# Self-attention: part of the softmax denominators summed by accumulating DMA chains, loops written out, score slots redistributed

**Profiler page.** One profiled execution on the slowest core, in us unless ns is written; L12 is line 12 of the kernel. 1 busy time (PEld: TensorE's weight loads), 2 busy tenths in 40 slices (PEclk: granted clock), 3 DMA queues, 4 the chain that ended last, 5 costly groups with the idle time before them and its releaser, 6 DMA issues. The chain is left out here.

```text
span 3504.4 us, 50814 instructions
## 1 busy us (share of the span) xinstructions
PE 3152.3 (90%) x16278; PEld 1803.4 (51%) x16278; DVE 2221.6 (63%) x4046; ACT 1609.8 (46%) x2933; POOL 1784.0 (51%) x605
## 2 busy tenths in 40 slices
PE   7997999999999999999999998696499994888578
PEld 6875444444444444444444443575255553666433
DVE  4334787777777777777877873463366663666423
ACT  2221466666666656666666666221045451222211
POOL 0001587878788778878787878000200002444255
PEclk9997899999999999999999999798699996999679
DMA  4546202112103020030211000597544444432531
GB/s 178 183 156 189 49 16 47 38 25 61 25 17 69 22 65 21 18 70 16 52 34 25 13 7 4 183 263 178 147 111 123 122 125 144 148 145 108 202 95 34
DMA packets 176929, 309.06 MB, mean 88 GB/s; under 512 B 30571, under 2 KB 58155, under 8 KB 173485
## 3 DMA queue, kind: packets, MB, share of 16 engines
q1 hardware_dynamic: 171014, 295.73, 29.2%
q0 software_dynamic: 5696, 10.52, 1.0%
HBM read 187.47 MB, written 126.04 MB: 89 GB/s over the span
## 5 line engine op out<-in xcount | busy, mean ns | idle before, releaser
L617 DVE TENSOR_REDUCE part_max<-ps_s 128x1 f32<-128x512 f32 x2048 | 1268.7, 680 | 310.0 <-PE ps_s L523 310.0
L504 POOL TENSOR_TENSOR added<-added,probs 128x2048 f32<-128x2048 f32 x288 | 1319.9, 4583 | 87.5 <-ACT probs L708 60.6
L708 ACT ACTIVATE probs<-ps_st 128x512 f32<-128x512 f32 x2048 | 1083.3, 600 | 584.1 <-PE ps_st L542 574.4
L542 PE MATMUL ps_st<-q_stack,k_stack 98*128 98x512 f32 x2048 | 861.2, 426 | 11.9 <-ACT probs L708 6.0
L523 PE MATMUL ps_s<-k_stack,q_stack 96*128 96x512 f32 x2048 | 837.8, 425 | 26.1 <-POOL max_parts L493 20.6
L542 PEld LDWEIGHTS ps_st<-q_stack,k_stack 98*128 98x128 f32 x2048 | 387.4, 190 | 517.5 <-ACT probs L708 316.8
L553 PE MATMUL ps_pv<-probs,v_sb 128*32 128x512 f32 x4096 | 548.1, 607 | 0.0
L523 PEld LDWEIGHTS ps_s<-k_stack,q_stack 96*128 96x128 f32 x2048 | 396.2, 194 | 194.6 <-DVE part_max L617 119.9
L504 POOL TENSOR_TENSOR added<-probs 128x2048 f32<-128x2048 f32 x32 | 146.5, 4579 | 303.6 <-ACT probs L708 303.6
L642 DVE RECIPROCAL ps_d<-ps_d 128x128 f32<-128x128 f32 x128 | 121.3, 952 | 109.6 <-PE ps_d L566 103.0
L1585 POOL MEMSET e_bias_rows<- 128x1024 f32 x1 | 1.0, 953 | 369.9 <-POOLq L46 369.9
(11 more groups left out here) (268 smaller groups left out, 3648.6 us busy)
## 6 DMA issues: line engine op xcount, KB each, us to landing
xq_stack<-q_parts SPq DMA_DIRECT2D x66, 384.0 KB
q_stack<-q_hi SPq DMA_DIRECT2D x64, 256.0 KB
k_stack<-k_hi SPq DMA_DIRECT2D x64, 256.0 KB
q_parts<-q_h_out SPq DMA_DIRECT2D x64, 256.0 KB, 4.9
x_in<-in_x_rows SPq DMA_DIRECT2D x8, 1024.0 KB
q_hi<-qk_h_out SPq DMA_DIRECT2D x8, 1024.0 KB
q_lo<-qk_l_out SPq DMA_DIRECT2D x8, 1024.0 KB, 6.4
k_hi<-qk_h_out SPq DMA_DIRECT2D x8, 1024.0 KB, 4.3
```

The lines of the kernel that those rows point to most:

```text
L504: pool.tensor_tensor(added[:, w % 2], left, probs[:, k % RING], ALU.add).then_inc(added_up, 1)
L542: pe.matmul(ps_st[:, n % BANKS], k_stack[:, w // BPB, j, k * P:(k + 1) * P], q_stack[:, w % 4, j], start=True, stop=True).then_inc(item_do ...
L617: dve.tensor_reduce(part_max[:, s:s + 1], ps_s[:, (w * SLOTS + s) % BANKS], AX.X, ALU.max)\
L708: act.activation(probs[:, k % RING, j], ps_st[:, n % BANKS], ACT.Exp, scale=SCALE).then_inc(item_used, 1)
```

**Timings so far.**

| what | before |
|---|---|
| median time, three runs | 3503.73 us |
| profiled execution: its time, its span | 3506.53 us, 3504.4 us |
| TensorE matmul busy, 400 to 900 us | 498.63 us of 500 (2779 matmuls) |
| the same, 900 to 1400 us (holds the loop's end) | 492.76 us of 500 (2707) |
| the same, 1400 to 1900 us | 498.11 us of 500 (2767) |
| granted TensorE clock in these three | 1.00, 0.99, 1.00 |
| one GpSimd addition of a 128x2048 tile (L504) | 4.58 us, 288 + 32 of them |
| GpSimd busy, 1400 to 1900 us | 406.61 us |
| DMA share and rate, 1400 to 1900 us | 0.16, 36 GB/s |
| denominator sums in the steps (L559) | 166.6 us busy, 1280 matmuls |

**Computes.**

```python
qkv = (x @ w_qkv.T).reshape(b, s, 3, H, hd)
...
scores = jnp.einsum('bhid,bhjd->bhij', q, k_blk) * scale
block_max = scores.max(axis=-1)
exp_s = jnp.exp(scores - block_max[..., None])
...
# out = sum over keys of exp_s * v, divided by the sum over keys of exp_s
```

**Modification.** Six of the 16 tiles of a unit are now summed by DMA in SBUF, in two chains: tile 1 is added into tile 2 and that into tile 3, and likewise 6 into 7 into 8. The last tile of each chain is summed by TensorE in steps 8 and 14 instead of the five direct sums. GpSimd adds the other ten tiles and issues the four transfers between its additions. The sum of its result moves to step 3 of the next unit, and VectorE's inversions with it. ScalarE waits for the links before it writes those ring buffers again. The slots of the first half change from 3, 2, 3, 4, 4, 4, 4 to 4, 4, 4, 4, 3, 3, 2. The loop of the two middle turns is written out on all engines.

```diff
-    SLOTS_AT = [3, 2, 3, 4, 4, 4, 4, 4, 5, 5, 5, 5, 4, 4, 0, 0]
+    SLOTS_AT = [4, 4, 4, 4, 3, 3, 2, 4, 5, 5, 5, 5, 4, 4, 0, 0]
...
-    ADDED = [0, 1, 2, 4, 5, 7, 8, 10, 11, 12, 13]
-    DIRECT = [k for k in range(KT) if k not in ADDED]
+    ADDED = [0, 4, 5, 9, 10, 11, 12, 13, 14, 15]
+    CHAINS = [(1, 2, 3), (6, 7, 8)]
+    TOTALS_AT = {8: 0, 14: 1}
+    LATE = 3
...
+        FREED = SLOTS_OF[LATE + 1][1]
...
-                with sp.Fori(0, TURNS - 1) as i:
+                for i in range(TURNS - 1):
...
+                def link(i, w, c, n):
+                    k = CHAINS[c][n + 1]
+                    pool.wait_ge(pv_done, at(i, w, KT, k + 1))
+                    if n:
+                        pool.wait_ge(chain_summed[c], at(i, w, 32, 16 * n))
+                    pool.dma_start(probs[:, k % RING].rearrange("p j q -> p (j q)"),
+                                   probs[:, (k - 1) % RING].rearrange("p j q -> p (j q)"),
+                                   accum_op=ALU.add).then_inc(chain_summed[c], 16)
...
+                        link(i, w, 0, 0)
+                        add(i, w, 0)
+                        add(i, w, 1)
+                        link(i, w, 0, 1)
+                        link(i, w, 1, 0)
+                        add(i, w, 2)
+                        add(i, w, 3)
+                        link(i, w, 1, 1)
+                        for n in range(4, ADDS):
+                            add(i, w, n)
...
-                    if k in DIRECT:
-                        if k == DIRECT[0] and not begins(i, w):
+                    if k in TOTALS_AT:
+                        c = TOTALS_AT[k]
+                        if c == 0 and not begins(i, w):
                             pe.wait_ge(normalized, at(i, w, 1, 0))
+                        pe.wait_ge(chain_summed[c], at(i, w, 32, 32))
                         for j in range(HEADS):
-                            mm = pe.matmul(ps_d[j * HD:(j + 1) * HD], ones[:], probs[:, k % RING, j],
-                                           start=(k == DIRECT[0]), stop=False)
+                            mm = pe.matmul(ps_d[j * HD:(j + 1) * HD], ones[:], probs[:, CHAINS[c][-1] % RING, j],
+                                           start=(c == 0), stop=False)
...
-                        added_totals(i, w)
+                            if k == LATE and not begins(i, w):
+                                added_totals(*unit_before(i, w))
...
-                                if not begins(i, w) and s < EARLY + TPB:
-                                    invert(*ended, s - EARLY)
+                                if not begins(i, w) and FREED <= s < FREED + TPB:
+                                    invert(*ended, s - FREED)
...
+                        for c, chain in enumerate(CHAINS):
+                            if old % KT in chain[:-1]:
+                                links = chain.index(old % KT) + 1
+                                act.wait_ge(chain_summed[c], at(i, w, 32, 16 * links - (0 if old >= 0 else 32)))
+                            if old % KT == chain[-1]:
+                                done = next(t for t, n in TOTALS_AT.items() if n == c)
+                                act.wait_ge(pv_done, at(i, w, KT, done + 1 - (0 if old >= 0 else KT)))
```

More of the change, by code:

```diff
@@ L380, in self_attention @@
         pv_done, dens_done, added_up = sem("pv_done"), sem("dens_done"), sem("added_up")
+        chain_summed = [sem(f"chain_summed{c}") for c in range(2)]
         raw_done, inverted, normalized = sem("raw_done"), sem("inverted"), sem("normalized")
@@ L390, in after, with unit_before @@
             return (i + 1, 0) if w == UPB - 1 else (i, w + 1)
+        def unit_before(i, w):
+            return (i, w - 1) if w else (i - 1, UPB - 1)
         def begins(i, w):
@@ L493, in _, with add @@
                 pool.memset(max_parts[:].bitcast(F32), 0.0).then_inc(ones_set, 1)
+                def add(i, w, n):
+                    k = ADDED[n + 1]
+                    if n == 0 and not (isinstance(i, int) and i == 0 and w < 2):
+                        pool.wait_ge(dens_done, at(i, w, 1, -1))
+                    pool.wait_ge(item_used, items(i, w, item(i, w, k, HEADS - 1) + 1))
+                    if n:
+                        pool.wait_ge(added_up, at(i, w, ADDS, n))
+                    left = added[:, w % 2] if n else probs[:, ADDED[0] % RING]
+                    pool.tensor_tensor(added[:, w % 2], left, probs[:, k % RING], ALU.add).then_inc(added_up, 1)
@@ L506, in _ @@
+                        add(i, w, 0)
[7 more added lines that the diff above has]
+                            add(i, w, n)
                 body(0)
-                with pool.Fori(1, TURNS - 1) as i:
+                for i in range(1, TURNS - 1):
                     body(i)
@@ L592, in body @@
                             weighted_values(i, w, k)
-                        added_totals(i, w)
+                            if k == LATE and not begins(i, w):
+                                added_totals(*unit_before(i, w))
+                    if last:
+                        added_totals(i, UPB - 1)
                 pe.wait_ge(ones_set, 3)
@@ L608, in _ @@
                 body(0, False)
-                with pe.Fori(1, TURNS - 1) as i:
+                for i in range(1, TURNS - 1):
                     body(i, False)
@@ L655, in body @@
                         two = after(*one)
-                        ended = (i, w - 1) if w else (i - 1, UPB - 1)
+                        ended = unit_before(i, w)
                         if exists(*one):
                             for s in range(EARLY, SLOTS):
-                                if not begins(i, w) and s < EARLY + TPB:
-                                    invert(*ended, s - EARLY)
+                                if not begins(i, w) and FREED <= s < FREED + TPB:
+                                    invert(*ended, s - FREED)
                                 slot_max(*one, s)
-                                if not begins(i, w) and s == EARLY + TPB - 1:
+                                if not begins(i, w) and s == FREED + TPB - 1:
                                     normalize(*ended)
@@ L686, in _ @@
                 body(0, False)
-                with dve.Fori(1, TURNS - 1) as i:
+                for i in range(1, TURNS - 1):
                     body(i, False)
@@ L701, in exponentials @@
                         old = k - RING
-                        if old % KT >= ADDED[0]:
-                            before = at(i, w, ADDS, adds_by(old) if old >= 0 else adds_by(KT + old) - ADDS)
-                            act.wait_ge(added_up, before)
+                        if old % KT in ADDED:
+                            act.wait_ge(added_up, at(i, w, ADDS, adds_by(old) if old >= 0 else adds_by(KT + old) - ADDS))
+                        for c, chain in enumerate(CHAINS):
[5 more added lines that the diff above has]
+                                act.wait_ge(pv_done, at(i, w, KT, done + 1 - (0 if old >= 0 else KT)))
                     for j in range(HEADS):
@@ L733, in _ @@
                 body(0, False)
-                with act.Fori(1, TURNS - 1) as i:
+                for i in range(1, TURNS - 1):
                     body(i, False)
```

**After the run.** Faster: a run takes 1.5% less time than it did.

| what | before | after |
|---|---|---|
| median time, four runs each | 3502.25 us | 3449.48 us (3447.99 to 3451.24) |
| ratio, 95% interval | | 0.985 (0.9833 to 0.9867) |
| span of the profiled execution | 3504.4 us | 3446.9 us |
| usual unit of the self-attention | 56.4 us in the loop, 56.2 outside | 54.1 us |
| first matmul of the stage behind it | at 2212.77 us | at 2156.05 us |

The kernel is 52.8 us faster. The first matmul of the next stage comes 56.7 us earlier in the profiled execution, nearly all of the 57.5 us between the spans, so the rest of this document is about that one stage. The medians are less far apart because the profiled execution of the kernel before, 3506.5 us, was 4.3 us slower than the median.

The account below looks back on a forecast made before the run. TensorE, 98 to 99% busy, was taken to bound the self-attention: 3504 - 84 (sums) - 11 (loop jump) = 3409 us, plus some 5 us for small new waits; predicted 3415 us, range 3398 to 3530 us.

Parts of the forecast that it names:

- 0.87 us a sum over 32 units: Self-attention on TensorE: five direct denominator sums a unit become two; three removed at 0.87 us in 32 units save 84 us.
- The loops: Self-attention loop's end: writing loops out removes the jump, a 4.60 us TensorE stop and slower matmuls behind it, saving 11 us.
- The transfers: Four accumulating 1 MB transfers a unit, issued by GpSimd between its 4.58 us additions; the first chain is the tight place.
- the tight link: First chain's second link: issued about 21.6 us into the unit, needed at about 28.6, leaving 7 us for issue and transfer.
- the way to slower: Link of 11 us or more: TensorE stops some 4 us every unit, then half pace, 8 us a unit, 3665 us; slower 0.21.
- GpSimd's additions keep up: GpSimd in a self-attention unit: nine additions take 41 us of 54, so it keeps up.
- some 5 us for small new waits: Allowance of some 5 us for small new waits, added to the 3409 us left after the removed sums and loop jump.

**Why the prediction was right in direction and too high in its gain.**

The forecast was 3415 us and 3449.5 us were measured: some 88 us of gain forecast, 53 us found. The main cause of the gain: TensorE bounds the self-attention stage, and three of its five denominator sums in each unit are gone. With three sums put back into each unit the kernel took 3528.9 us instead of 3449.5, 79.5 us more, and the usual unit grew from 54.13 to 56.70 us, 0.86 us a sum. The forecast was 84 us from 0.87 us a sum over 32 units; this step held.

The loops: the forecast was 11 us for the jump at the loop's end, a 4.6 us stop and slow matmuls behind it. Written out alone in the kernel before, they gave 16 us (3486.0 against 3502.0). By its trace the stage shortened by 12.5 us, about 10.5 us of it in the unit that had held the jump and the rest from some 0.2 us in each unit inside the loop. This step held, a little small. The 3.5 us between stage and time are no more than what the stages behind, which are the same in all these kernels, differ by from one profiled execution to another (1283 to 1292 us).

The transfers: a link is one transfer of 1 MB that adds a tile into the next. The forecast gave issue and transfer of the tight link 7 us, and named a link of 11 us or more in every unit as the way to slower. A link holds GpSimd for 0.88 us and lands 7.1 us after its issue, so in the usual unit the sum just finds it there: it was issued at 1437.65 us and used at 1445.51 us, 0.8 us more than the median needs. The forecast held here by this narrow margin and partly by luck, as its 6.4 us were those of a plain store. GpSimd's additions keep up, as forecast: a matmul waited for them only once, at the stage's end.

The step that failed is the term of "some 5 us for small new waits". What stood in its place was about 38 us, in three parts, counted in the profiled executions against the kernel before with its loops written out:

- VectorE, about 16 us. Three sums less should have brought the usual unit from 56.17 us to 53.6; it takes 54.13, 0.53 us more, times 31. The four reciprocals and the product stand between the maxima of the scores, and where they stand TensorE waits for free score buffers. With the reciprocals cut to one column and the links too small to be late, a unit fell from 54.13 to 53.18 us, so in this kernel they cost 0.95 us. The kernel before had lost some 0.41 us in its step 2 (3.24 us where a step of three slots takes 2.83), which is put down to the same reciprocals by their place; they were not cut there. Before, the reciprocals stood between the maxima of steps 0 and 1, with four steps of four slots before the small reductions that close a half's maxima; now they stand between those of steps 4 and 5, and the reductions come right behind, at the end of step 6. That this neighbourhood is what doubled the loss is argued from the order, and was not tried by itself.
- Late links, 12 us. With links a sixteenth as large, the kernel took 3433.8 us instead of 3449.5, and the first to the last unit's end took 12.4 us less. Where the loads of new keys and values run, they take about half of the DMA engines' time, a link takes up to 12.6 us, and TensorE stops up to 2.2 us and then runs at half pace for a while: the longest of these units is 57.8 us, 3.6 us over the usual. The forecast had taken the length of a transfer from a store in another stage and had not weighed these loads.
- The end of the stage, 9.5 us. Tiles 9 to 15 go one after another through GpSimd, which catches up in the next unit; the last unit has none. TensorE stood 13.4 us for the last total instead of 4.2, and from the last unit's end to the next stage's first matmul it was 41.5 us instead of 32.0. The forecast had looked at GpSimd's sum in a unit (41 of 54 us) and not at where its work ends.

The three are 38 us. For the stage that makes -12.5 (loops) - 80 (31 units of three sums at 0.86 us) - 2.5 (the first unit, which ended so much earlier) + 38 = -57 us, with -56.7 us measured by the start of the next stage. The medians differ by 52.8 us; the 4 us between come from the executions compared: the profiled one of the kernel before was 4.3 us slower than its median.

The forecast did not weigh the slots at all, and they are worth as much as the sums: with the slots left as they were, all else as in the change, the kernel took 3534.8 us, 85 us more, and was slower than before. Step 5 took 5.5 us, where other steps with as many slots take 3.1, and in some three of four units the clock fell behind it. The total that moves to step 3 takes VectorE's reciprocals with it, and score slots had to be thinned where they land.

**What to carry to other kernels.**

Work taken off the bounding engine comes back at its own duration, but each piece that moves with it (here reciprocals on another engine, 1 MB transfers, additions at the end of a unit) has to be laid against what stands in its new place: count the second engine's work in those few steps, not in the whole unit. If a cut at one suspected cost leaves the time as it is, look at the lengths of the repeats before dropping the theory: here the cut made the usual unit 0.9 us shorter, and deadlines missed elsewhere ate it. The last repeat has nobody behind it to hide late work.

**What the runs showed of the hardware.**

- An accumulating DMA of a 128 x 2048 fp32 tile from SBUF to SBUF, issued by GpSimd, takes 0.88 us of GpSimd and lands in 7.1 us (6.8 to 13.2); one of 128 x 128 in 2.3 us (up to 9.1).
- It shares the DMA engines with SyncE's loads: while these took 47.6% of the engines' time, the large one landed in up to 12.6 us, and the small one in up to 8.0 us in the same place. The Trainium skill says as much ("DMA: Bandwidth & Descriptors", section "Issuing engines are not separate DMA queues"): transfers of all issuing engines run on the same 16 DMA engines and interleave. The trace agrees.
- A stop of TensorE of only 2.2 us was followed by 3.6 us at a mean granted clock of 0.60, with matmuls 0.42 us apart instead of 0.23. The score matmuls' waits for VectorE in the kernel after, 0.2 us at most, were followed by none; with the slots as they were, waits of 0.3, 0.7 and 0.7 us in one step were, at a mean granted clock of 0.63.
- The jump at the end of a loop whose body is eight units stopped TensorE for 4.6 us and VectorE for 6.6 us, once for two passes, and the granted clock was 0.50 in the 6.7 us behind it.
